# Rotary embedding: the exchange of halves in one ScalarE operation for two heads, its bias added on VectorE

## What was changed

ScalarE moves each half of the partitions for both heads of a step in one Copy without a bias. Two new small copies at the start put the biases, halves exchanged, into `bias_swap`. VectorE multiplies by the sine head by head, and adds that bias in the same operation.

```diff
@@ sems and buffers
+        bias_swap = sb("bias_swap", [P, HQK])
+        bias_swapped = sem("bias_swapped")
@@ ScalarE: exchange(p, j)
                 mid = HEAD_DIM // 2
-                for i in range(2):
-                    w = BQ + 2 * j + i
-                    src = at(name)[:, i * P:(i + 1) * P]
-                    act.activation(qk_swap[0:mid, i0 % NQK, i, :], src[mid:, :], ACT.Identity, bias=vec[mid:, w:w + 1])
-                    last = act.activation(qk_swap[mid:, i0 % NQK, i, :], src[0:mid, :], ACT.Identity,
-                                          bias=vec[0:mid, w:w + 1])
-                last.then_inc(swapped, 1)
+                src = at(name)[:, 0:2 * P].rearrange("p (a s) -> p a s", a=2)
+                act.activation(qk_swap[0:mid, i0 % NQK], src[mid:], ACT.Copy)
+                act.activation(qk_swap[mid:, i0 % NQK], src[0:mid], ACT.Copy).then_inc(swapped, 1)
@@ ScalarE: start
             copy_out("vec", vec[:], at("vec")[:, 0:NVEC])
+            wait_drained(act, "vec")
+            act.activation(bias_swap[0:HEAD_DIM // 2, :], vec[HEAD_DIM // 2:, BQ:BQ + HQK], ACT.Copy)
+            act.activation(bias_swap[HEAD_DIM // 2:, :], vec[0:HEAD_DIM // 2, BQ:BQ + HQK], ACT.Copy).then_inc(bias_swapped, 1)
@@ VectorE: rotate(p, j)
                 if j == 0:
                     wait_drained(dve, ("cs", 2 * p + 1))
+                    dve.wait_ge(bias_swapped, 1)
...
                 drain_done(name, ins)
-                part = qk_swap[:, i0 % NQK]
-                dve.tensor_tensor(part, part, sinT[:, tokens].unsqueeze(1).to_broadcast([P, 2, P]), ALU.mult)\
-                   .then_inc(rope_parts, 1)
+                for i in range(2):
+                    part = qk_swap[:, i0 % NQK, i, :]
+                    ins = dve.scalar_tensor_tensor(out=part, in0=part, scalar=bias_swap[:, 2 * j + i:2 * j + i + 1],
+                                                   in1=sinT[:, tokens], op0=ALU.add, op1=ALU.mult)
+                ins.then_inc(rope_parts, 1)
```

## The computation

```python
h = _rms_norm(x, ln1_w)                                   # x: 256 chosen tokens
q  = (h @ wq + bq).reshape(S, N_HEADS, HEAD_DIM)          # 16 heads of 128
kk = (h @ wk + bk).reshape(S, N_KV_HEADS, HEAD_DIM)       # 8 heads of 128
q  = q  * cos + _rotate_half(q)  * sin                    # rotate_half: (-second half, first half)
kk = kk * cos + _rotate_half(kk) * sin
# causal softmax attention, output projection, MLP, gate, scatter back, layer norm
```

## Baseline

| what | value |
|---|---|
| time, median of 3 | 494.52 us |
| the profiled execution: its time, its span | 495.5 us, 493.8 us |
| busy in the span: TensorE / VectorE / ScalarE / GpSimd | 84% / 62% / 63% / 58% |
| mean granted TensorE clock | 0.948 |
| GpSimd's addition (L1590), 24 times | 743 ns each, 30.4 us idle before them for VectorE's L1331 |
| ScalarE's copy of the vectors out of PSUM (L900, 128x42), once, near the start | 207 ns |
| where the rotation lies in the span | 350 to 409 us |

### Its profile

One profiled execution on the slowest core, in us unless ns is written; L12 is line 12 of the kernel. 1 busy time (PEld: TensorE's weight loads), 2 busy tenths in 40 slices (PEclk: granted clock), 3 DMA queues, 4 the chain that ended last, 5 costly groups with the idle time before them and its releaser, 6 DMA issues.

```text
span 493.8 us, 6513 instructions
## 1 busy us (share of the span) xinstructions
PE 415.6 (84%) x2021; PEld 251.6 (51%) x2021; DVE 308.5 (62%) x600; ACT 310.8 (63%) x674; POOL 285.6 (58%) x261
## 2 busy tenths in 40 slices
PE   5988898799999799799867789775967888999991
PEld 4433453444445344346324356342754767887881
DVE  0302573587666599882689967999387266554355
ACT  4255688983786994476794486961584597543142
POOL 2010187686987889677889769995472144332012
PEclk9998999979999999899997799989987999999997
DMA  6102501005101004201003215760400000000013
GB/s 231 45 0 84 133 23 43 21 2 156 60 23 42 23 1 98 74 24 40 8 17 72 82 41 168 232 263 0 172 0 3 0 1 1 2 0 1 1 43 128
DMA packets 18710, 29.11 MB, mean 59 GB/s; under 512 B 2698, under 2 KB 10676, under 8 KB 18420
## 3 DMA queue, kind: packets, MB, share of 16 engines
q1 hardware_dynamic: 18676, 28.70, 18.6%
HBM read 22.27 MB, written 2.23 MB: 50 GB/s over the span
## 4 chain that ended last, share of the span: by engine, by line
PE 42%; ACT 18%; DVE 11%; issue 9%; POOL 8%; POOLq 0%; DVEq 0%; ACTq 0%
PE bank L536 7%; PE bank L552 6%; ACT loop_buf L1025 5%; ACT front_a L1035 5%; PE bank L673 4%; POOL state L1561 3%; PE bank L849 3%; PE bank L825 3%; PE bank L617 2%; ACT state L1059 2%; PE bank L639 2%; DVE state L1185 2%; PE bank L857 1%; PE bank L574 1%; ACT state L1060 1%
## 5 line engine op out<-in xcount | busy, mean ns | idle before, releaser
L1185 DVE TENSOR_TENSOR_SCAN state<-front_a,bank 128x512 f32<-128x512 f32 x88 | 102.7, 1205 | 44.6 <-PE bank L536 22.9
L536 PEld LDWEIGHTS bank<-ident,loop_buf 128*128 128x128 f32 x512 | 60.5, 146 | 84.4 <-issue 41.2
L536 PE MATMUL bank<-ident,loop_buf 128*128 128x128 f32 x512 | 85.3, 290 | 18.4 <-ACT loop_buf L1025 17.1
L1035 ACT ACTIVATE front_a<-loop_buf,a_neg 128x512 f32<-128x512 f32 x128 | 84.6, 712 | 8.2 <-DVE copy L1185 5.4
L1025 ACT ACTIVATE loop_buf<-copy,b_rows 128x256 f32<-128x256 f32 x190 | 78.9, 495 | 0.1
L552 PE MATMUL bank<-front_c,conv_raw 128*128 128x512 f32 x128 | 60.8, 608 | 3.3 <-ACT front_c L900 2.0
L1185 DVE TENSOR_TENSOR_SCAN copy<-front_a,bank 128x512 f32<-128x512 f32 x40 | 47.3, 1209 | 24.7 <-PE bank L536 11.5
L1561 POOL TENSOR_TENSOR state<-state,front_a 128x1024 f32<-128x1024 f32 x22 | 53.1, 2417 | 9.5 <-DVE state L1185 9.4
L1561 POOL TENSOR_TENSOR state<-state,c_own 128x1024 f32<-128x1024 f32 x22 | 52.0, 2368 | 9.8 <-DVE state L1185 9.1
L673 PE MATMUL bank<-state,fold 128*64 128x512 f32 x176 | 50.2, 648 | 0.8 <-POOL state L1561 0.8
L1574 POOL TENSOR_TENSOR loop_buf<-copy,b_rows 128x512 f32<-128x512 f32 x31 | 33.6, 1083 | 26.0 <-ACT copy L900 23.2
(11 more groups left out here) (203 smaller groups left out, 759.1 us busy)
## 6 DMA issues: line engine op xcount, KB each, us to landing
front_a<-c_stage SPq DMA_DIRECT2D x32, 128.0 KB, 2.8
c_own<-c_stage SPq DMA_DIRECT2D x32, 128.0 KB, 2.9
loop_buf<-front_b SPq DMA_DIRECT2D x32, 128.0 KB, 2.4
copy<-in_L_attn_x SPq DMA_DIRECT2D x4, 512.0 KB, 3.7
front_b<-in_L_ffn_wo SPq DMA_DIRECT2D x1, 2048.0 KB, 10.0
copy<-in_L_ffn_wq SPq DMA_DIRECT2D x1, 2048.0 KB, 8.2
out<-loop_buf SPq DMA_DIRECT2D x3, 512.0 KB, 3.0
conv_raw<-in_L_attn_conv_w SPq DMA_DIRECT2D x2, 512.0 KB, 3.9
```

Source lines behind the costliest of these rows:

```text
L536: return pe.transpose(dst, src, ident[:])
L1035: act.activation(decay[:, u % NDA, :], delta_wide[:, b % 2, k, :], ACT.Exp, scale=a_neg[:, k, m:m + 1]).then_inc(decay_made, 1)
L1185: dve.tensor_tensor_scan(state[t % NH][:, j, :], decay[:, u % NDA, :], bank[BU_BANK[u % NBU]][:], 0.0, ALU.mult, ALU.add).then_inc(scanned, 1)
```

## Expected

ScalarE was taken to bound the head-pair rotation, then VectorE at 1.12 us a pair. Second tile -5.0, first tile -0.8 + 0.2, start +0.2 sum to -5.4 us; predicted 489.2 us, 8 in 10 between 487.2 and 491.8.

## On the chip

Run time went down by 0.66%.

The changed kernel takes 491.57 us (median of 21, 486.91 to 497.36) against 494.77 us for the kernel before, measured beside it (median of 21, 492.01 to 499.35). The ratio is 0.9934, 95% interval [0.9913, 0.9955]: faster by 0.66%, or 3.2 us. The prediction was 489.2 us, range 487.2 to 491.8.

A forecast was written before the change was run, and what follows sets the result against it.

The forecast's parts named there:

- ScalarE sets the pace of the second token tile: Second token tile, rotation of head pairs: ScalarE's four exchanges set 1.51 us a pair; two bias-free ones need about 0.80.
- VectorE takes over: Second token tile after the change: VectorE becomes the limit at 1.12 us a pair; GpSimd and four-deep buffer rings are not.
- A step of 1.12 us: Rotation of one head pair: VectorE's four biased products, 1.04 us, taken as 1.12 with semaphores and GpSimd's addition beside it.
- way to the slower side: Rotation: products reading SBUF twice collide with GpSimd's additions, a pair takes 1.55 us, the kernel 496 us; no separate chance given.
- The 11 intervals: Second token tile: 11 intervals between head pairs, each shortened from 1.51 to 1.12 us, gain 4.3 us.
- 0.94 us for a whole step of VectorE: First tile before the change: VectorE's work for a whole pair run back to back, read as 375.43 to 376.37.
- The softmax starts as much earlier as the pace allows: End of second tile: ScalarE's value copies also come earlier, so the softmax should start about 5.0 us sooner.
- first exchange done sooner: Start of the second tile's rotation: the first exchange finishes sooner, gain 0.7 us.
- The first tile, 0.8 gained and 0.2 lost: First tile: exchanges on the chain near 361 us gain 0.8 us; VectorE's own rotations near 375 us lose 0.2.
- The start, 0.2 us lost: Kernel start: two tiny bias copies, about 0.2 us each, of which 0.2 us may show.
- The chances: Whole kernel: 0.53 faster by over 1% (mark 489.6 us), 0.45 within 1%, 0.02 slower by over 1%.

## Review

### Why the prediction held, and where its steps missed

**The main cause.** The kernel became 3.2 us faster (491.57 against 494.77 us) because ScalarE's four biased exchanges, 1.51 us a step of two heads, no longer set the pace of the rotation. With ScalarE's old exchanges put back and VectorE's new products kept, the time was 494.26 us against 494.29, and the step was 1.51 us again. With the merged bias-free copies alone, the sine product in one operation as before and the exchanged half's bias left out, it was 488.33 us against 494.29, ratio 0.9847. Leaving out the bias is enough for the pace: with four exchanges a step as before, each without a bias, an exchange took 275 ns instead of 364 and the step was 1.28 us as in the full change; merging the heads gave 0.36 us more, once. The gain is not larger because a new limit stands close behind: VectorE's sine products are held up by GpSimd's addition, the next addition waits for them, and the step comes to 1.28 us.

**That ScalarE sets the pace of the second token tile, and that VectorE takes over: right.** After the change VectorE works without a gap there and ScalarE waits 0.51 us a step. The two merged copies take 381 and 375 ns, 0.79 us a step where 0.80 was forecast.

**A step of 1.12 us: the term that failed.** It was taken as VectorE's own 1.04 us plus 0.08 us for semaphores and for GpSimd's addition beside it, and GpSimd was said to be no limit. The step measured 1.28 us. The two do not run side by side where both of VectorE's tensor operands lie in SBUF. The prediction had this collision as its way to the slower side, with 1.55 us a step: the right mechanism, sized too high there and too low in the sum. With GpSimd's addition cut to a quarter of the tokens, VectorE's step was 1.04 us and its sine pairs took 0.60 us instead of 0.84; with the addition done twice, the step was 1.82 us and the pairs took 1.37. The cosine products, which read one tensor from PSUM, took 0.60 or 0.61 us a pair in every case. This is the content of the Trainium skill's page "SBUF — State Buffer", section "Who interferes with whom": a VectorE instruction with two SBUF inputs contends with a GpSimd instruction that reads SBUF, and one blocks while the other holds the shared port; one with at most one SBUF input, outside its two-port performance modes, does not contend. The traces agree, with 0.60 against 0.84 us for a pair. Single records place the hold: a sine product that meets an addition ends as if it had begun 0.53 us after the addition's start, and the addition keeps its 0.72 us. The trace before already held the sign: the sine product's median was 414 ns and its longest 717 ns, and the latter lies beside an addition:

```profile
376.51 0.73 POOL L1590 TENSOR_TENSOR loop_buf<-state 128x256 f32<-128x256 f32 x1 [5.54 <-DVE state L1331]
...
376.81 0.72 DVE L1331 TENSOR_TENSOR state<-state,sinT 128x256 f32<-128x256 f32 x1
```

The 11 intervals therefore gave 16.60 - 13.86 = 2.7 us instead of 4.3. The prediction also read 0.94 us for a whole step of VectorE off the chain, which shows a start only from where the piece before it ends; in VectorE's timeline the two steps start 0.86 us apart. The sum did not use it.

**The softmax starts as much earlier as the pace allows: wrong by 0.9 us.** From the last step's start to the first maximum the kernel took 0.93 us before and 1.85 after. Of that, 0.50 us is a wait for TensorE, whose transposes and value products (4.3 us, in order behind its last step) became the next limit; the rest is the longer step itself, 1.35 against 0.93 us. With GpSimd's addition cut the same wait grew to 1.69 us. So the second tile gave 0.63 (first exchange done sooner, forecast 0.7) + 2.74 - 0.92 = 2.45 us where 5.0 were forecast.

**The first tile, 0.8 gained and 0.2 lost: the sum right (0.61) by luck, the way wrong.** Up to the placing of the chosen tokens the changed kernel is 0.39 us later: with the merged copies alone they are placed 0.20 us earlier than before, with VectorE's new products alone 0.43 us later. The gain in the profile is TensorE's: behind the placing, its granted clock is at 0.50 for a shorter time, and its gather of the chosen tokens takes 5.31 us instead of 6.31. No run shows why. VectorE's added work seems to cost here: with the sine product of the first tile in one unbiased operation the tokens are placed 0.50 us earlier, the clock stays at 1.00 (2.4 GHz), the gather takes 3.68 us, and this tile is 2.14 us shorter. That kernel took 489.77 us against 493.95 for the kernel before, ratio 0.9923 [0.9880, 0.9966], so its time alone does not set it apart from the full change. For it speaks that in the eight profiles of this study, one of each kernel, the clock stayed up in exactly the three that placed the tokens earliest, though the third and the fourth lie only 0.11 us apart (27.23 and 27.34 us). What decides whether the clock falls is shown only in part. The three profiles without a fall had TensorE idle for 1.54, 1.87 and 1.89 us ahead of the gather. Of the five with one, four had idled 2.21 to 3.22 us; the kernel before had idled 1.89, but 1.12 more just before that.

**The start, 0.2 us lost: not seen.** The two copies take 221 ns each and fill an idle time; ScalarE's next work that waits for TensorE begins at 12.12 us instead of 12.07.

**The chances.** 0.53 went to a gain over 1% and 0.45 to a change within 1%; the latter came. The time stands inside the range, but only 0.2 us from its slow end: the forecast gain of 5.4 us was 2.2 us too large, all of it from the second tile. The direction and ScalarE's part were foreseen; the collision was taken too small, TensorE's work behind the rotation was missing, and the width of the range covered both.

### What to carry to other kernels

When work moves onto VectorE as an operation with two tensors from SBUF, count GpSimd's SBUF operations in the same loop against it rather than compare the two: the step here, 1.28 us, is close to the sum of the addition and the sine products, 0.72 + 0.52 us, and neither VectorE's own 1.04 nor GpSimd's 0.72. The sum is a rule of thumb: with the addition done twice it gives 2 x 0.72 + 0.52 = 1.96 us, and the step was 1.82. Look at the longest instance of a group beside its median; a 414 ns product that once took 717 can tell of a collision that becomes the rule once the pace is faster. And behind the limit that is taken away, list what each engine has in order after it: TensorE's 4.3 us of other products made VectorE wait 0.50 us at the end of the second tile, and 1.69 us when the rotation was faster still.

### What the hardware showed that was not expected

- Leaving the per-partition bias out took ScalarE's 64x128 move from 364 to 275 ns, 89 ns less. The Trainium skill's page "ScalarE: Activation LUTs", section "What ACT_TABLE_LOAD costs", gives about 93 ns for each such pointer operand; the trace agrees. Doubling the columns then cost 106 ns (275 to 381).
- Moves between the two halves of the partitions did not overlap with one another: two 64x256 ones start 0.39 us apart and take 0.38, while two 128x256 copies that stay on their partitions take 0.66 us together at 381 ns each. No run took the crossing away, so its part in this is open.
- In a collision in the second tile only VectorE paid: GpSimd's addition took 0.72 to 0.73 us with and without one, while a 128x128 sine product took 0.57 or 0.88 us instead of 0.34, as if held until 0.53 us after the addition's start.
- Placing the tokens 0.50 us earlier in the first tile went with a gather that is 1.63 us shorter on TensorE (3.68 against 5.31 us), at a granted clock of 1.00 instead of 0.50. It is one profile of each kernel, so that the one brings the other is likely and not shown.
